# Attention scores that contract over each head's own 32 rows, two heads in turn on different rows of the array

### What is the reference?

```python
q_s = (x @ wq + bq).reshape(b, l, h, d).transpose(0, 2, 1, 3)
k_s = (x @ wk + bk).reshape(b, l, h, d).transpose(0, 2, 1, 3)
v_s = (x @ wv + bv).reshape(b, l, h, d).transpose(0, 2, 1, 3)
q_p = (x @ wqp + bqp).reshape(b, l, h, p, 3).transpose(0, 2, 1, 3, 4)
k_p = (x @ wkp + bkp).reshape(b, l, h, p, 3).transpose(0, 2, 1, 3, 4)
logits_s = jnp.einsum('bhid,bhjd->bhij', q_s, k_s) * d ** (-0.5)
dot = jnp.einsum('bhipk,bhjpk->bhij', q_p, k_p)
qsq = jnp.sum(q_p * q_p, axis=(-1, -2))
ksq = jnp.sum(k_p * k_p, axis=(-1, -2))
pdist2 = qsq[..., :, None] + ksq[..., None, :] - 2.0 * dot
logits = logits_s - pdist2 * pscale[None, :, None, None]
attn = jax.nn.softmax(logits, axis=-1)
out_s = jnp.einsum('bhij,bhjd->bhid', attn, v_s)
out_s = out_s.transpose(0, 2, 1, 3).reshape(b, l, c)
out = out_s @ wo + bo
```

### What was edited?

Keys are stored once for four heads, `[128, 2, COLS]`, in place of a zero-padded copy for each head, and one activation writes them where four did. Scores and shifted scores take the 32 rows of one head in both operands. The loops run over the two heads of a half inside the loop over the tiles, so that consecutive matmuls of a call are of different heads; the same order is taken for the values. The second half's scores are issued as one call ahead of the first half's transposed maxima, where before one head stood ahead of them and one behind. One buffer holds the shifted queries where there were two, and the clears of keys and shifted queries at the phase's start are gone.

```diff
-        k_2 = [sb(f"k{n}", [128, HEADS, COLS]) for n in range(2)]
+        k_2 = [sb(f"k{n}", [128, 2, COLS]) for n in range(2)]
...
-        q2 = [sb(f"q_shifted{e}", [128, HALF]) for e in range(2)]
+        q2 = sb("q_shifted", [128, HALF])
...
             for n in range(2):
                 nc.gpsimd.memset(vx2[n][:, :, :, :], 0.0).then_inc(preset, 1)
-                nc.gpsimd.memset(k_2[n][:, :, :], 0.0).then_inc(preset, 1)
-                nc.gpsimd.memset(q2[n][:, :], 0.0).then_inc(preset, 1)
...
-            def scores(r, u, hh, q_, k_):
+            def scores(r, u, e, q_, k_):
                 b, g = u // 2, u % 2
                 for qt in range(2):
                     c = HALF * b + ROWS * qt
-                    last = T.matmul(at[0:ROWS, hh, HALF * qt:HALF * qt + SEQ], lhsT=q_[:, g, c:c + ROWS],
-                                    rhs=k_[:, 4 * g + hh, HALF * b:HALF * b + SEQ], start=True, stop=True)
-                if hh % 2 == 1:
-                    last.then_inc(s_mm, 1)
+                    for hh in (2 * e, 2 * e + 1):
+                        head = slice(32 * hh, 32 * hh + 32)
+                        last = T.matmul(at[0:ROWS, hh, HALF * qt:HALF * qt + SEQ], lhsT=q_[head, g, c:c + ROWS],
+                                        rhs=k_[head, g, HALF * b:HALF * b + SEQ], start=True, stop=True)
+                last.then_inc(s_mm, 1)
...
-                for hh in (2 * e, 2 * e + 1):
-                    for kt in range(2):
-                        c = HALF * b + ROWS * kt
+                for kt in range(2):
+                    c = HALF * b + ROWS * kt
+                    for hh in (2 * e, 2 * e + 1):
+                        head = slice(32 * hh, 32 * hh + 32)
                         last = T.matmul(at[0:ROWS, hh, HALF * kt:HALF * kt + HALF],
-                                        lhsT=k_[:, 4 * g + hh, c:c + ROWS], rhs=q2[e][:, :], start=True, stop=True)
+                                        lhsT=k_[head, g, c:c + ROWS], rhs=q2[head, :], start=True, stop=True)
                 last.then_inc(st_mm, 1)
...
-                for hh in (2 * e, 2 * e + 1):
-                    for kt in range(2):
-                        n = ROWS - kt
+                for kt in range(2):
+                    n = ROWS - kt
+                    for hh in (2 * e, 2 * e + 1):
                         last = T.matmul(xb[32 * hh:32 * hh + 32, 0:HALF],
                                         lhsT=vx[0:n, 2 * b + kt, 4 * g + hh, :],
...
                     scores(r, u, 0, q_, k_)
-                    scores(r, u, 1, q_, k_)
...
-                    scores(r, u, 2, q_, k_)
+                    scores(r, u, 1, q_, k_)
                     maxima(r, u, 0)
-                    scores(r, u, 3, q_, k_)
...
-                    for hh in range(4):
-                        rows = slice(32 * hh, 32 * hh + 32)
-                        x = A.activation(k_[rows, 4 * (n - 2) + hh, :], pb[rows, 2, 0:COLS], ACT.Identity,
-                                         bias=m.biask[rows, n - 2:n - 1])
+                    x = A.activation(k_[:, n - 2, :], pb[:, 2, 0:COLS], ACT.Identity, bias=m.biask[:, n - 2:n - 1])
```

More of the change, by code:

```diff
@@ L645, in _ @@
                 nc.gpsimd.memset(vx2[n][:, :, :, :], 0.0).then_inc(preset, 1)
-                nc.gpsimd.memset(k_2[n][:, :, :], 0.0).then_inc(preset, 1)
-                nc.gpsimd.memset(q2[n][:, :], 0.0).then_inc(preset, 1)
             nc.gpsimd.memset(mp[:, :, :, :], 0.0).then_inc(preset, 1)
             nc.gpsimd.memset(nhalf[:, :], -0.5).then_inc(preset, 1)
-            pool.wait_ge(preset, 9)
+            pool.wait_ge(preset, 5)
             for n in range(2):
                 nc.gpsimd.memset(vx2[n][:, :, :, HD:HD + 1], 1.0).then_inc(preset, 1)
-            pool.wait_ge(preset, 11)
+            pool.wait_ge(preset, 7)
             def patches(f):
@@ L707, in _ @@
             T = nc.tensor
-            pe.wait_ge(preset, 11)
+            pe.wait_ge(preset, 7)
             def embed(f):
@@ L959, in _ @@
             A = nc.scalar
-            act.wait_ge(preset, 11)
+            act.wait_ge(preset, 7)
             def conv(f):
@@ L1143, in shifted @@
                 dve.wait_ge(mT_mm, 8 * r + (2 * u + e + 1))
-                V.tensor_tensor(q2[e][k, :], q_[k, g, HALF * b:HALF * b + HALF], xb[k, 256:256 + HALF],
+                V.tensor_tensor(q2[k, :], q_[k, g, HALF * b:HALF * b + HALF], xb[k, 256:256 + HALF],
                                 ALU.add).then_inc(q2_ready, 1)
@@ L1284, in routed @@
                 weights(step, s)
-            dve.wait_ge(preset, 11)
+            dve.wait_ge(preset, 7)
             step = Steps(dve, own_f, STEPS_F)
```

### Where does the old version spend its time?

The page is one execution under the profiler, slowest core; times in us unless marked ns, Lnnn a source line. Parts: engine busy times, 40 slices in busy tenths (PEclk is TensorE's granted clock), DMA queues, the critical chain, the costliest instruction groups (busy, mean ns, idle before and its releaser), DMA issues. The chain is left out here.

```text
span 4810.4 us, 52970 instructions
## 1 busy us (share of the span) xinstructions
PE 2830.9 (59%) x15034; PEld 1929.8 (40%) x15035; DVE 2160.5 (45%) x6422; ACT 1079.6 (22%) x2380; POOL 2424.5 (50%) x1285
## 2 busy tenths in 40 slices
PE   4979999999999999674323332333334999300000
PEld 3857666676767777452112121121112555200000
DVE  3035565555656665433555555555533444211111
ACT  0034333333334333141111011101101444100000
POOL 0012333334333433506888888888852000488887
PEclk9989999999999999786555555555556999755555
DMA  4600000000000000052111111111101111111111
GB/s 179 260 5 9 11 11 9 9 8 10 8 6 6 7 5 4 4 174 50 20 21 20 21 20 20 21 20 21 20 14 34 57 58 59 37 31 32 31 31 30
DMA packets 357476, 167.60 MB, mean 35 GB/s; under 512 B 224567, under 2 KB 342793, under 8 KB 353980
## 3 DMA queue, kind: packets, MB, share of 16 engines
q0 software_dynamic: 229376, 51.48, 7.3%
q1 hardware_dynamic: 111420, 107.23, 6.8%
q10 hardware_dynamic: 16640, 8.39, 0.6%
HBM read 103.83 MB, written 62.62 MB: 35 GB/s over the span
## 5 line engine op out<-in xcount | busy, mean ns | idle before, releaser
L674 POOL DMA_INDIRECT scratch_buf<-xf,slot_i x256 | 553.6, 2162 | 146.0 <-issue 142.2
L1526 POOL DMA_INDIRECT scratch_buf<-s_xg,s_slot_i x256 | 563.0, 2199 | 109.8 <-issue 87.8
L1510 POOL DMA_INDIRECT s_gathered<-scratch_y,s_slots x256 | 555.5, 2170 | 99.5 <-issue 59.4
L2166 POOL DMA_INDIRECT o_gathered<-scratch_y,o_slots x256 | 551.9, 2156 | 97.9 <-issue 68.3
L668 POOL TENSOR_TENSOR rstd<-var_eps,nhalf 97x4 f32<-97x4 f32 x32 | 32.5, 1014 | 815.9 <-DVE var_eps L1163 815.9
L755 PE MATMUL scores<-k,q 128*97 128x193 f32 x2048 | 426.3, 342 | 0.0
L775 PE MATMUL scores<-q_shifted,k 128*97 128x194 f32 x2048 | 390.5, 334 | 33.5 <-DVE q_shifted L1144 32.4
L775 PEld LDWEIGHTS scores<-q_shifted,k 128*97 128x97 f32 x2048 | 329.0, 166 | 70.0 <-DVE q_shifted L1144 48.9
L1596 PE MATMUL s_tr_ps<-cst,s_xg 97*128 97x97 f32 x128 | 29.0, 381 | 554.7 <-DVE s_xg L1781 554.7
L755 PEld LDWEIGHTS scores<-k,q 128*97 128x97 f32 x2048 | 311.2, 165 | 70.5 <-issue 46.4
L1136 DVE TENSOR_REDUCE maxima<-scores 97x4 f32<-97x772 f32 x256 | 245.6, 959 | 172.3 <-PE scores L755 167.6
(11 more groups left out here) (379 smaller groups left out, 5940.2 us busy)
## 6 DMA issues: line engine op xcount, KB each, us to landing
patches<-in_xpat SPq DMA_DIRECT2D x16, 2432.0 KB, 8.8
t_rows<-scratch_buf SPq DMA_DIRECT2D x204, 64.0 KB, 1.7
scratch_y<-t_out SPq DMA_DIRECT2D x51, 256.0 KB, 2.3
scratch_buf<-zrow SPq DMA_DIRECT2D x8, 1024.0 KB, 27.3
x_rows<-scratch_buf SPq DMA_DIRECT2D x16, 512.0 KB, 4.3
scratch_y<-x_out ACTq DMA_DIRECT2D x16, 512.0 KB, 6.3
scratch_buf<-xf,slot_i POOLq DMA_INDIRECT x256, 5.2
x_w<-in_w SPq DMA_DIRECT2D x16, 256.0 KB, 6.2
```

What stands on the lines that cost most here:

```text
L674: nc.gpsimd.indirect_dma_start(out=d["buf1"], out_offset=bass.IndirectOffsetOnAxis(ap=sli[:, n:n + 1], axis=0), in_=xf[:, n % TILES, :], i ...
L1510: nc.gpsimd.indirect_dma_start(out=ga[:, n, :], out_offset=None, in_=d["y1"], in_offset=bass.IndirectOffsetOnAxis(ap=sl[:, n:n + 1], axis= ...
L1526: nc.gpsimd.indirect_dma_start(out=d["buf2"], out_offset=bass.IndirectOffsetOnAxis(ap=sli[:, n:n + 1], axis=0), in_=xg[:, n % TILES, :], i ...
L2166: nc.gpsimd.indirect_dma_start(out=ga[p][:, n, :], out_offset=None, in_=d["y2"], in_offset=bass.IndirectOffsetOnAxis(ap=sl[p][:, n:n + 1], ...
```

### How long did it take before?

| | |
|---|---|
| time, median of 3 runs | 4816.35 us (4812.11 to 4819.75) |
| profiled execution, span | 4810.4 us (its time outside the profile is not listed) |
| TensorE matmul, busy | 2830.9 us (59%) |
| VectorE, busy | 2160.5 us (45%) |
| GpSimd, busy | 2424.5 us (50%) |
| ScalarE, busy | 1079.6 us (22%) |
| matmuls of the scores (line 755), 2048 records | 426.3 us, mean 342 ns |
| matmuls of the shifted scores (line 775), 2048 records | 390.5 us, mean 334 ns |
| matmuls with the values (line 785), 2048 records | 206.3 us |
| from 980 to 1480 us: busy TensorE, VectorE, ScalarE, GpSimd | 478.75, 300.19, 190.50, 188.29 us |
| granted TensorE clock from 980 to 1480 us, of full speed | 1.00 |

### Did it help?

Change in run time: +6.2%.

The changed kernel takes 5119.15 us, median of 4 runs (5081.14 to 5139.53), against 4816.58 us before. The ratio is 1.062, with a 95% interval from 1.0577 to 1.0662: slower by 6%, where 4703 us had been forecast. The profiled execution took 5115.64 us, its span is 5113.7 us.

The account below looks back on a forecast made before the run. GpSimd's unchanged scatter arc was taken to limit the gain of a nearly full TensorE: 2.6 us in 28 passes, 73 us, plus 32 us and 8 us, sum 113 us, giving 4703 us, between 4630 and 4800.

Parts of the forecast that it names:

- Two heads on separate 32-row strips of the array run side by side: TensorE's score and shifted-score calls: two heads overlap, 0.69 us less per call, 11 us of a pass of about 54 us.
- A pass has two parts on GpSimd: GpSimd in a pass: the arc with scatters, mean 27.8 us, stays; only the rest shrinks, giving 51.3 us instead of 53.9.
- The way back: GpSimd, from the end of the first rstd to the next second rstd: 26.8 and 25.5 us before, 23.5 us forecast.
- The sum for 23.5 us: Five of 16 calls, 3.4 us shorter; about 0.7 us becomes waits for VectorE's maxima, 1 us goes to wait and clock.
- TensorE waits some 5 us for the shifted queries: That wait was 2.56 us before; with the clock's recovery behind it, it was put at 1 us of a pass.
- The strongest way to a slower kernel: Strips don't overlap, two units of each pass wait 0.7 us more: about 4850 us; slower had a chance of 0.17.
- The clears of the padded keys at the start of the phase go: Start of the token phase: dropping these clears saves some 8 us.
- The forecast's 32 us for the four passes without scatters: Token phase: four passes without scatters gain about 8 us each, 32 us.

### Why was the prediction wrong?

The main cause of the slowdown is TensorE's granted clock. When scores and shifted scores contract over 32 rows of the array instead of 128, the granted clock of the token phase (1.00 is 2.4 GHz, 0.50 is 1.2 GHz) falls from 0.99 to 0.68, though TensorE works nearly all the time: it is busy 1880.00 us of 1994 us, and was busy 1618.68 us of 1693 us, so 261 us more of busy time and 40 us more of idle time. The phase grew by 301 us, of 303 us in the whole span. Three runs isolate it. With the old order of calls and only the contraction cut to 32 rows, the clock was 0.64 and the kernel took 5291.65 us against 4815.7 us. With the contraction cut to 64 rows, where calls take the same 1.54 us at the full clock as over 128 rows and TensorE waits less (10.8 us instead of 20.6 us of the 500 us from 980 us on), the clock was 0.82 and the time 5170.56 us; in 37 us without any idle time the clock stayed at 0.50. With the changed kernel left as it is and matmuls over all 128 rows added to it, the clock was 0.92 and the time fell from 5119.15 us to 4844.04 us. The other half of the change, the new order of calls alone over all 128 rows, left the clock at 0.99 and cost 12 us.

Point by point, each step of the forecast and what became of it:

- Two heads on separate 32-row strips of the array run side by side, 0.69 us less for each of 16 calls of a pass, 11 us of TensorE time. Right. A call takes 0.90 us at the full clock instead of 1.55 us, 0.65 us less, which is 10.4 us for 16 calls. An estimate from the token phase gives the same (its length times its mean clock, over 32 passes): a pass comes to 42.4 us at the full clock (62.3 us at 0.68) instead of 52.4 us (52.9 us at 0.99), 10 us less. With the contraction cut in the old order of calls, one head's 4 records took 0.89 us and the 8 records of two heads, on two strips, 0.91 us. The Trainium skill, "TensorE: Matmul & The Clock Gate", Part 3 on packing small matmuls, states that matmuls addressed to separate 32x32 tiles of the array run concurrently; the trace agrees, by these two durations.
- A pass has two parts on GpSimd: some 28 us from its second rstd over the eight scatters to the first rstd of the next pass, which do not shrink, and the way from there to that pass's second rstd, which falls from 26.15 us to 23.5 us. The first part was right: 28.0 us after the change. The way back took 35.5 us, because TensorE's calls on it ran mostly at the half level: its clock there was 0.63. The sum for 23.5 us had a slip of its own, which did not turn the sign: 26.15 us less 3.4 us of shorter calls, plus 0.7 us and 1 us of new waits and clock, is 24.4 us, and over 28 passes the forecast would have been some 25 us later.
- TensorE waits some 5 us for the shifted queries, and the clock has to recover behind such a wait; 1 us of a pass for that. This is the step that failed, and it was not only too small a term: it took the wait for the reason, and put the price that the narrower contraction itself has in clock at nothing, with no row to show that. The clock's price, by the estimate above, is 62.3 - 42.4 = 19.9 us in a pass. Waits do not make it: those for the shifted queries came to 57.8 us in the whole phase (67 waits) at a clock of 0.68, and to 57.3 us (67 waits) at 0.99 with the new order alone over 128 rows. And the clock is at the half level in stretches without a wait, such as 273 to 296 us (0.50), where the kernel before, with the same calls over 128 rows, runs at 1.00 from 276 us on. The Trainium skill, "TensorE: Matmul & The Clock Gate", Part 1 on the clock gate, states that the clock is set by how busy TensorE has been; by busy time as the profile counts it the measurement differs (37.00 us busy of 37 us at 0.50 with the scores cut to 64 rows), and the measurement decides.
- The strongest way to a slower kernel is that strips don't overlap, about 4850 us. The direction was given a chance, but the mechanism was the wrong one. Strips overlap, and the waits that the moved call opens cost little: with the new order alone, over 128 rows, the kernel took 4827.99 us, 12 us more than before.
- The clears of the padded keys at the start of the phase go, some 8 us. Nearly nothing of it was there to be had. The clears took 8.31 us before and 2.66 us after, but another wait stood behind them: VectorE's one-hot codes, which TensorE's first matmul needs, waited 8.63 us for the last clear before and 7.28 us for the transfer of the text tokens after. The first matmul started at 250.85 us instead of 249.50 us, 7.50 us behind the first clear instead of 8.96 us. The forecast's 32 us for the four passes without scatters was not isolated.

What stays open: the trace does not show by what measure the clock is granted, only that fewer rows in these calls lower it and that added work over all rows raises it. The added matmuls also fill waits, so that run alone would not tell the two apart; the run with the scores cut to 64 rows does. Nor is it shown whether the rows in use count as such or the changes between narrow and full calls do; the calls cut to 64 and to 32 rows stand in the same order among the same full ones, and their clocks differ (0.82 and 0.64), so the number of such changes is not all of it. The rows that the cut leaves out held padding, zeros in the keys, so the clock did not go with useful work.

### What carries over to other kernels?

Before narrow tiles replace full ones in a TensorE-bound stage, read the granted clock of that stage and reckon the change at both clock levels: packing that saves TensorE an estimated 10 us of 52 us in a pass lost 9.4 us here because the clock went from 0.99 to 0.68. After such a change read the granted clock first, before waits and busy shares, which hardly moved (TensorE busy 470 us of 500 us against 479 us). Where the clock has fallen, work over the whole array next to the narrow calls can give it back, as the 275 us show by which the changed kernel got faster with 32 added records in each pass, though here the added work ate the gain and the kernel ended 0.5% above the one before.

### What did the runs show of the hardware that was not expected?

- In this kernel the granted clock goes with the rows that the scores contract over: the mean over the token phase was 0.99 with 128 rows, 0.82 with 64 rows and 0.64 with 32 rows, in the same order of calls, with TensorE's matmuls busy for 1618.68 of 1693 us, 1981.90 of 2013 us and 2077.32 of 2157 us.
- Two heads on different 32-row strips overlap also when one head's matmuls are all issued ahead of the other's: 8 records took 0.91 us in sequence and 0.90 us in turn.
- The kernel cut to 32 rows in the old order ran slower than the changed one, 5291.65 us against 5119.15 us, at about the same work in a pass (43.2 and 42.4 us at the full clock) and a lower clock (0.64 against 0.68). Why its clock is lower was not tried.
